# Graph attention with residual and norm: normed rows written over x, and one late store of tiles 0 to 51

## The edit

`y_out` is gone. `scaled` writes the normed rows into `x_all`, over the rows of x that `joined` has already added. One store takes tiles 0 to 51 from `x_all`, issued behind the last adjacency transfer once batch 12 is normed; each later batch has a store of its own behind it. VectorE's wait for earlier stores is gone. A second path, which this input doesn't take (it runs only when a flag is set), loads x again and norms into a spare place.

```diff
-        y_out = sb("y_out", [P, 2, TG, F])
...
-            def store(n):
-                sp.wait_ge(s_y, n + 1)
-                sp.dma_start(out_rows[:, batches[n][0]:batches[n][-1] + 1, :], y_out[:, group[n] % 2, local[n], :]
-                             ).then_inc(s_out[group[n] % 2], 16)
-
...
-                for b in range(FOURS - 1):
-                    if m == DC * (latest[b] + 9) + RA:
-                        store(b)
-            for n in range(FOURS - 1, NB):
-                store(n)
+            sp.wait_ge(s_y, FOURS)
+            sp.dma_start(out_rows[:, 0:TG * FOURS, :], x_all[:, 0:TG * FOURS, :]).then_inc(s_out, 16)
+            for n in range(FOURS, NB):
+                tiles = slice(batches[n][0], batches[n][-1] + 1)
+                sp.wait_ge(s_y, n + 1)
+                sp.dma_start(out_rows[:, tiles, :], x_all[:, tiles, :]).then_inc(s_out, 16)
...
-            for k in range(2):
-                act.wait_ge(s_out[k], 16 * sum(1 for n in range(NB) if group[n] % 2 == k))
+            act.wait_ge(s_out, 16 * (1 + NB - FOURS))
...
-                if out_stores(n):
-                    dve.wait_ge(s_out[g2], 16 * out_stores(n))
                 for t in range(ts.start, ts.stop):
-                    op = nc.vector.tensor_scalar(y_out[:, g2, t, :], res[:, g2, t, :], moments[:, g2, t, 0:1],
+                    op = nc.vector.tensor_scalar(x_all[:, TG * group[n] + t, :], res[:, g2, t, :], moments[:, g2, t, 0:1],
                                                  rstd[:, g2, t, 0:1], ALU.subtract, ALU.mult)
                 op.then_inc(s_y, 1)
```

More of the change, by code:

```diff
@@ L240, in gat_norm @@
         s_adj_last = sem("s_adj_last")
-        s_out = [sem(f"s_out{k}") for k in range(2)]
+        s_out = sem("s_out")
         s_fin = sem("s_fin")
@@ L253, in gat_norm @@
         c_xt = sem("c_xt")
+        c_xin = sem("c_xin")
         c_wh = sem("c_wh")
@@ L281, in gat_norm @@
          c_tedge) = (c_tiles[:, k, :] for k in range(13))
+        g_y = spare[:, 18 * P:19 * P]
         c_sums = spare[:, 13 * P:13 * P + FV].rearrange("p (t f) -> p t f", t=1)
@@ L291, in wh_bank @@
             return 4 + k % 4
-        def out_stores(n):
-            return sum(1 for k in range(n) if group[k] % 2 == group[n] % 2 and group[k] < group[n])
         def list_bank(n):
@@ L350, in _ @@
                 sp.wait_ge(s_fin, 1)
+                sp.dma_start(x_all[:, :, :], x_rows).then_inc(c_xin, 16)
                 sp.dma_start(c_xtile, x_t[:, 0:P]).then_inc(c_xt, 16)
@@ L365, in _ @@
                     sp.wait_ge(c_y, g + 1)
-                    sp.dma_start(out_rows[:, bass.ds(g, 1), :].rearrange("p o f -> p (o f)"), y_out[:, 0, 0, :]
+                    sp.dma_start(out_rows[:, bass.ds(g, 1), :].rearrange("p o f -> p (o f)"), g_y
                                  ).then_inc(c_out, 16)
@@ L924, in _ @@
                 dve.wait_ge(c_whsb, NT)
+                dve.wait_ge(c_xin, 16)
                 nc.vector.tensor_copy(t_col[:, :], vals[:, :, F]).then_inc(c_set, 1)
@@ L1025, in _ @@
                     dve.wait_ge(c_rstd, g + 1)
-                    nc.vector.tensor_scalar(y_out[:, 0, 0, :], g_res[:, 0, :], mean[:, 0, 0:1], g_rstd[:, 0, 0:1],
+                    nc.vector.tensor_scalar(g_y, g_res[:, 0, :], mean[:, 0, 0:1], g_rstd[:, 0, 0:1],
                                             ALU.subtract, ALU.mult).then_inc(c_y, 1)
```

## The program it belongs to

```python
Wh = h @ W
Wh1 = Wh @ a[:OUT_F, :]
Wh2 = Wh @ a[OUT_F:, :]
e = jax.nn.leaky_relu(Wh1 + Wh2.T, ALPHA)
attention = jnp.where(adj > 0, e, jnp.float32(NEG_FILL))
attention = jax.nn.softmax(attention, axis=1)
h_prime = attention @ Wh
return jax.nn.elu(h_prime)
...
x = _layernorm(x + _L0_gnn_ref(adj, x, L0_gnn_W, L0_gnn_a), axis=-1)
```

## Baseline

| what | value |
|---|---|
| time, median of 3 runs (lowest to highest) | 780.64 us (780.35 to 781.46) |
| the profiled execution's own time | 781.93 us |
| its span in the trace | 779.8 us |
| ScalarE busy | 589.8 us (76%) |
| VectorE busy | 443.3 us (57%) |
| GpSimd busy | 418.1 us (54%) |
| TensorE matmul busy | 368.0 us (47%) |
| moved by DMA | 299.58 MB, mean 384 GB/s |
| last adjacency transfer issued | 719.97 us |
| last normed rows written | 772.38 us, for 0.35 us |

### One profiled run, no edit

The page is one execution under the profiler, slowest core; times in us unless marked ns, Lnnn a source line. Parts: engine busy times, 40 slices in busy tenths (PEclk is TensorE's granted clock), DMA queues, the critical chain, the costliest instruction groups (busy, mean ns, idle before and its releaser), DMA issues. The chain is left out here.

```text
span 779.8 us, 16446 instructions
## 1 busy us (share of the span) xinstructions
PE 368.0 (47%) x6364; PEld 320.2 (41%) x6364; DVE 443.3 (57%) x1774; ACT 589.8 (76%) x485; POOL 418.1 (54%) x403
## 2 busy tenths in 40 slices
PE   5932323537362542737264463726345372666422
PEld 5821213426262431726153352615244262565422
DVE  4593326373554828264563737455382766777694
ACT  2895567776969878796978878696977869699923
POOL 1010567647273765727375573737466477756570
PEclk9955555756556575655656565655656575665656
DMA  8999999999999999999999999999999999999610
GB/s 345 426 403 427 419 404 411 404 420 405 419 408 411 418 401 418 408 411 410 408 412 403 408 404 415 408 411 406 405 403 404 402 409 403 406 394 405 238 29 24
DMA packets 36016, 299.58 MB, mean 384 GB/s; under 512 B 9434, under 2 KB 11498, under 8 KB 18912
## 3 DMA queue, kind: packets, MB, share of 16 engines
q1 hardware_dynamic: 23040, 276.97, 86.7%
q0 software_dynamic: 12896, 21.54, 7.9%
HBM read 298.32 MB, written 8.45 MB: 393 GB/s over the span
## 5 line engine op out<-in xcount | busy, mean ns | idle before, releaser
L437 ACT ACTIVATE mask_ring<-adj_ring,half 128x2048 bf16<-128x2048 int32 x256 | 498.1, 1999 | 144.2 <-DMA adj_ring<-adj_t 142.4
L409 POOL DMA_INDIRECT vals<-table,nbr_i x320 | 347.7, 1087 | 273.3 <-DVE nbr_i L652 151.8
L1070 PE MATMUL psum<-pack,mask_ring 128*128 128x8 bf16 x4096 | 147.2, 169 | 364.4 <-ACT mask_ring L437 364.3
L1070 PEld LDWEIGHTS psum<-pack,mask_ring 128*128 128x128 bf16 x4096 | 129.8, 103 | 404.5 <-ACT mask_ring L437 397.5
L1101 PE MATMUL psum<-vals,ident 128*128 128x129 f32 x640 | 124.3, 362 | 3.8 <-DVE vals L752 2.7
L1101 PEld LDWEIGHTS psum<-vals,ident 128*128 128x128 f32 x640 | 112.0, 266 | 4.1 <-DVE vals L752 4.1
L598 DVE MAX8 word<-psum 128x8 f32<-128x512 f32 x64 | 44.6, 697 | 119.7 <-PE psum L1070 119.7
L415 POOL DMA_INDIRECT vals<-table,over_i x64 | 64.6, 1009 | 21.5 <-issue 18.9
L773 DVE TENSOR_SCALAR den<-psum 128x4 f32<-128x4 f32 (+2 forms) x20 | 3.1, 154 | 80.8 <-PE psum L1104 80.8
L752 DVE TENSOR_TENSOR vals<-vals,wgt 128x2580 f32<-128x2580 f32 (+2 forms) x20 | 46.3, 2313 | 0.7
L603 DVE MAX8 word<-left 128x8 f32<-128x512 f32 x64 | 44.5, 695 | 2.2
(11 more groups left out here) (130 smaller groups left out, 480.0 us busy)
## 6 DMA issues: line engine op xcount, KB each, us to landing
adj_ring<-adj_t SPq DMA_DIRECT2D x127, 2048.0 KB
vals<-table,nbr_i POOLq DMA_INDIRECT x320
table<-vals POOLq DMA_DIRECT2D x4, 1040.0 KB, 20.6
x_all<-x SPq DMA_DIRECT2D x8, 512.0 KB, 6.6
out<-y_out SPq DMA_DIRECT2D x13, 256.0 KB, 16.9
adj_ring<-adj_t SPq DMA_DIRECT2D x2, 1024.0 KB, 17.3
vals<-table,over_i POOLq DMA_INDIRECT x64, 6.8
out<-y_out SPq DMA_DIRECT2D x5, 128.0 KB, 6.0
```

Of the source, the lines that this page charges most:

```text
L409: nc.gpsimd.indirect_dma_start(out=found[:, k, t, s, :], out_offset=None, in_=table, in_offset=bass.IndirectOffsetOnAxis(ap=nbr_i[:, k, t, ...
L437: nc.scalar.activation(mask_ring[:, n % RM].rearrange("p q i -> p (q i)"), adj_ring[:, m % RA, n % DS * CJ:(n % DS + 1) * CJ].rearrange("p ...
L1070: op = nc.tensor.matmul(psum[:, it % 4, at:at + WJ], mask_ring[:, n % RM, q, :], pack[:, :], start=False, stop=True, skip_group_check=True)
```

## On the chip

Faster: a run takes 1.3% less time than it did.

The changed kernel took 771.32 us (median of 4 runs, 770.03 to 772.12) against 781.05 us (780.35 to 781.93, 4 runs): a ratio of 0.987, 95% interval 0.9855 to 0.9885, so 9.73 us less. The profiled execution of the changed kernel took 771.82 us, with a span of 769.8 us against 779.8.

What follows compares the result with a forecast made beforehand. Transfers bound the kernel up to the last adjacency transfer, at about 405 GB/s, then VectorE bounds the tail. 780.64 - 7.8 - 5.2 + 0.8 = 768.4 us, range 765.5 to 772.5.

Steps and rivals of the forecast that it cites:

- The wait, 5.2 us: In VectorE's tail: removing its 5.20 us wait for a store behind the last adjacency transfer saves 5.2 us, nothing else replacing it.
- The moved stores, 7.8 us: Between adjacency transfers: moving twelve 256 KB stores behind the last frees 3.15 MB, 7.8 us at 405 GB/s, for earlier last masks.
- The give-back, 0.8 us: In the tail: 0.8 us lost because GpSimd's last gathers only just follow the earlier VectorE, and to shared bandwidth.
- The strongest way to the other side: Last tiles: ScalarE paces, none of 7.8 us arrives, gathers wait behind the whole large store; 783.8 us; slower given 0.04.

## Afterwards

### Why the prediction was right, and one term too large

The kernel became faster by two causes that add, as forecast. The first: the twelve stores of 256 KB no longer stand between the adjacency transfers that bound the kernel. The last four masks started at 731.92, 730.43, 731.37 and 731.46 us in the four kernels that had twelve early stores (the kernel before, the changed one with the early stores put back, and two that keep the late store and have twelve such stores to scratch memory added, at the old place and at another), mean 731.30, and at 725.92, 726.20 and 725.40 in the three that had none, mean 725.84: 5.5 us. In the times they were worth 4.5 to 5.5 us (putting them back cost 4.49 us, adding twelve 4.7 and 5.5). The second: VectorE no longer waits 5.20 us for a store queued behind the last adjacency transfer. With the early stores put back and only that wait gone the kernel took 775.81 us against 780.76; with the stores left late and a wait of 4.50 us put back it took 774.7 against 771.32.

- **The wait, 5.2 us: right.** The prediction took off the full length of the wait, because the masks and their packing were done some 5.2 us before VectorE came to them. From the end of the last masks to the words of tile 63 it took 5.73 us in the kernel before and 0.65 us in the changed one, 5.08 us less. The argument that nothing else stood close behind the wait also held: TensorE's packing of the last mask then held VectorE for only 0.41 us. One slip of the prediction changes nothing in this: the rows that waited are those of tiles 56 and 57, not of tile 59, whose rows VectorE wrote only at 762.12 us, behind the words of tile 63. The store that they waited for is the first of the line of stores behind the last adjacency transfer, and VectorE was released 17.6 us after its issue. SyncE of the kernel before:

```profile
719.97 0.44 SPq L339 DMA_DIRECT2D adj_ring<-adj_t  x1
720.45 52.64 SPq L322 DMA_DIRECT2D out<-y_out  x8
```

- **The moved stores, 7.8 us: the mechanism right, the size too large; this is the term that failed.** It was priced as the stores' 3.15 MB at the 405 GB/s of the stage, as if the rate stayed the same without them. Measured in the masks it was 5.5 us. The rate doesn't stay: with twelve early stores the core moved 244.90 MB in the stretch from 100 to 700 us, without them 244.28, so about 1.5 us of the missing 2.3 is throughput that went away with the stores; the other 0.8 is less than the 1.5 us by which the mask starts of the four kernels with stores differ among themselves. More stores at other places cost nearer to their bytes (36 added to the twelve: 22.59 us, 0.63 us each), while twelve cost about 5 us at either of two places (4.7 and 5.5 us). Why the first ones ride cheaply, whether in gaps that the loads leave or as writes beside reads, was not settled.
- **The give-back, 0.8 us for GpSimd's gathers and for the large store's share of the bandwidth: the size met by chance, the reason not borne out.** Without the large store the kernel took 770.59 us, 0.73 us less and within the noise, and with twelve early stores the time was the same with it (775.96) as without it (775.81); a cost of up to about a microsecond is not excluded. GpSimd did run without a break, as was expected: its last gather started at 752.01 us against 760.17, 8.15 us earlier, where the words of tile 63 came 11.08 us earlier. But VectorE's waits behind the words of tile 63 came from TensorE and ScalarE, none from a gather.

Yet the profiled execution did lose 1.02 us there. A part that the trace shows is the last tile's product, which the last normed rows need. Timelines of TensorE around it, first of the kernel before, then of the changed one:

```profile
766.81 1.58 PE L1101 MATMUL psum<-vals,ident 128*128 128x129 f32 x10 [2.69 <-DVE vals L752]
768.18 0.64 PE L1104 MATMUL psum<-vals,spread 128*128 128x129 f32 x2
```

```profile
756.48 2.52 PE L1093 MATMUL psum<-vals,ident 128*128 128x129 f32 x10 [2.69 <-DVE vals L745]
758.79 0.64 PE L1096 MATMUL psum<-vals,spread 128*128 128x129 f32 x2
```

The same ten products took 1.58 us before and 2.52 us now, 0.94 us more. VectorE then took up their sum, first in the kernel before, then in the changed one:

```profile
768.88 0.15 DVE L773 TENSOR_SCALAR den<-psum 128x1 f32<-128x1 f32 x1
```

```profile
759.47 0.16 DVE L766 TENSOR_SCALAR den<-psum 128x1 f32<-128x1 f32 x1 [0.83 <-PE psum L1096]
```

That was 759.47 - 734.25 = 25.22 us behind the words of tile 63, against 768.88 - 745.33 = 23.55 us before, 1.67 us more. In the kernel before ScalarE was not ready for the sum, since it was loading a table until 769.90 us; so only 1.02 of the 1.67 us came through to the end. Busy time by windows, the last-tile window of each, the kernel before first; behind the busy times of the engines stand the granted TensorE clock, the DMA share and GB/s:

```profile
766.70:769.00 2.30, 2.01 (x12) 1.71 (x12) 2.12 (x11) 0.67 (x2) 0.00 (x0) 0.75 0.01 4
```

```profile
756.40:759.60 3.20, 2.95 (x12) 2.65 (x12) 2.19 (x11) 1.58 (x2) 0.00 (x0) 0.50 0.03 11
```

Before these products TensorE had been idle for 2.69 us in both. The granted clock was 0.75 on average in the first window: 1.00, the upper level of 2.4 GHz, up to 767.6 us, and 0.50, the lower level of 1.2 GHz, from 768.0 us on. In the second it was 0.50 all through. The Trainium skill, page "TensorE: Matmul & The Clock Gate", Part 1, names two states of this clock, 1.2 and 2.4 GHz. The trace agrees, with 1.00 and 0.50 in these windows.

That the slower end belongs to the change is not shown. In the eight profiled kernels the stretch from the words of tile 63 to the last normed rows took 26.5 to 28.1 us with the same work on VectorE: 28.07 in the changed kernel, 28.03 with twelve stores added at another place, 26.58 with them at the old place. The first two had 2.52 us for those ten products, the third 2.01. But the products don't settle that spread: the shortest stretch, 26.47 us with the early stores put back, had 2.10 us for them, and with each early store written four times they took 1.38 us and the stretch still 27.8. The four runs of the changed kernel spread over 2.1 us. The shortest, 770.03 us, had the highest mean granted clock, 0.619; but with the early stores put back the shortest run (774.76 us) had 0.599 and the longest (777.79 us) 0.610, so that the clock accounts for this spread is not shown either.

The strongest way to the other side, that ScalarE would pace the last tiles and the gathers stand behind the whole large store, did not come about: the last masks came 5.5 us earlier, and no gather held up VectorE.

Sum in the two traces: 6.0 us from the masks, 5.1 from the wait, 1.0 given back at the end; 10.0 in the spans, 9.73 in the medians, against 12.2 forecast.

### What to carry to other kernels

Price a transfer that is moved out of a saturated stage below its bytes: here the stage kept 70% of the price in the masks (5.5 of 7.8 us) and 4.5 to 5.5 us in the times, in part because the rate fell a little once the loads ran alone. Look for waits on a store that is queued behind long loads; what such a wait is worth is seen at the next thing that would hold the engine, here the last mask, 5.1 us earlier than the words taken from it. And a large store that nobody waits for early can overlap a tail that hardly moves data: without it the core moved 46 GB/s from 730 to 734 us and 19 GB/s from 734 to 738, and 3.41 MB more there cost 0.7 us by one comparison of medians and nothing by the other, no more than the noise.

### What the runs showed of the hardware

Two things were not expected. One core alone moved 407 GB/s over 600 us of loads, and 408 to 411 GB/s with 12 to 48 stores among them. The Trainium skill, page "DMA: Bandwidth & Descriptors", section "Where 436 GB/s comes from", gives 435 GB/s for the fabric and about 358 GB/s, half of what a memory stack gives two cores, as the limit that binds between device memory and SBUF. These traces, with one core running, lie at 407 to 411 GB/s, above the second figure and below the first; for a core alone the measurement decides. The other is the granted clock at the very end: the same ten products of the last tile took 1.38 us at a granted clock of 1.00 (in the kernel that wrote each early store four times) and 2.52 us at 0.50 (in the changed kernel).
